# Vision block: positions and bias as a 17-row product, parameters as rows, patch groupings dealt out anew

**Trace summary.** One profiled execution on the slowest core, in us unless ns is written; L12 is line 12 of the kernel. 1 busy time (PEld: TensorE's weight loads), 2 busy tenths in 40 slices (PEclk: granted clock), 3 DMA queues, 4 the chain that ended last, 5 costly groups with the idle time before them and its releaser, 6 DMA issues.

```text
span 101.9 us, 2800 instructions
## 1 busy us (share of the span) xinstructions
PE 87.2 (86%) x1107; PEld 72.5 (71%) x1107; DVE 73.0 (72%) x187; ACT 46.5 (46%) x107; POOL 55.3 (54%) x77
## 2 busy tenths in 40 slices
PE   4997999797899698889989989999999999878500
PEld 2366899695687557769868549989999999846300
DVE  5838776767568977988877669499449598599320
ACT  0086750042634274398594043993736932333300
POOL 7703219603399999999994640779413425220320
PEclk9999999999999999999999999999999999999995
DMA  2999988949991212120000000000000000110011
GB/s 37 388 340 320 270 123 265 138 156 395 323 323 48 57 39 57 27 48 0 6 0 6 3 0 0 0 0 0 0 0 0 6 3 0 56 47 6 0 51 51
DMA packets 9933, 9.15 MB, mean 90 GB/s; under 512 B 3648, under 2 KB 8896, under 8 KB 9920
## 3 DMA queue, kind: packets, MB, share of 16 engines
q1 hardware_dynamic: 8384, 7.52, 26.5%
q10 hardware_dynamic: 1536, 1.44, 5.0%
HBM read 7.91 MB, written 0.52 MB: 83 GB/s over the span
## 4 chain that ended last, share of the span: by engine, by line
PE 33%; POOL 31%; DVE 14%; issue 6%; ACT 6%; ACTq 4%; POOLq 1%; DVEq 0%
PE bank L351 25%; PE bank L343 6%; POOL w_lo L1360 5%; POOL ternary_space L1392 5%; POOL w_lo L1399 4%; POOL hb_space L1450 3%; DVE early L1176 3%; POOL xhat L1435 3%; POOL xhat L1436 3%; ACTq L780 2%; POOL rstd L1365 2%; ACT early_r L788 2%; ACTq L778 1%; DVE stats L1008 1%; DVE early_r L966 1%
## 5 line engine op out<-in xcount | busy, mean ns | idle before, releaser
L351 PE MATMUL bank<-early_r 128*128 128x256 f32 x88 | 12.4, 289 | 1.6 <-ACT early_r L922 0.9
L351 PEld LDWEIGHTS bank<-early_r 128*128 128x128 f32 x88 | 11.0, 190 | 2.3 <-ACT early_r L922 1.4
L351 PE MATMUL bank<-late_r,w_hi 128*128 128x256 f32 x64 | 11.7, 287 | 0.0
L900 ACT ACTIVATE ff_space<-bank,b1c 128x256 f32<-128x256 f32 x16 | 8.0, 501 | 6.6 <-PE bank L351 6.6
L351 PEld LDWEIGHTS bank<-late_r,w_hi 128*128 128x128 f32 x64 | 9.3, 191 | 0.8 <-issue 0.8
L811 ACT ACTIVATE early<-turned_rows 128x64 f32<-128x64 f32 x16 | 4.1, 255 | 10.7 <-DVE turned_rows L1004 10.5
L453 PEld LDWEIGHTS bank<-AT,early 128*32 128x32 f32 x240 | 4.3, 109 | 6.1 <-ACT early L811 4.3
L453 PE MATMUL bank<-AT,early 128*32 128x64 f32 x240 | 6.4, 224 | 2.4 <-ACT early L811 2.3
L1365 POOL TENSOR_TENSOR rstd<-var,neg_half 128x2 f32<-128x2 f32 (+1 forms) x5 | 3.9, 782 | 8.4 <-DVE var L1018 4.9
L351 PE MATMUL bank<-w_hi,early_r 128*128 128x256 f32 x40 | 8.3, 286 | 0.0
L351 PE MATMUL bank<-proj_in,early 128*128 128x256 f32 x32 | 7.8, 388 | 0.4 <-DVE early L1068 0.4
(11 more groups left out here) (159 smaller groups left out, 232.9 us busy)
## 6 DMA issues: line engine op xcount, KB each, us to landing
ff_space<-in_L_attn_W_dram SPq DMA_DIRECT2D x2, 1024.0 KB, 10.0
early<-in_x_dram SPq DMA_DIRECT2D x3, 512.0 KB, 7.3
early<-in_L_tok_W_dram ACTq DMA_DIRECT2D x3, 256.0 KB, 3.3
x<-in_L_tok_pos_emb_dram ACTq DMA_DIRECT2D x4, 128.0 KB, 9.0
out_dram<-early SPq DMA_DIRECT2D x4, 128.0 KB
cst<-in_consts_dram SPq DMA_DIRECT2D x1, 456.0 KB, 4.6
a_in<-in_L_attn_A_dram SPq DMA_DIRECT2D x1, 256.0 KB, 9.9
proj_in<-in_L_attn_Wb_dram SPq DMA_DIRECT2D x1, 256.0 KB, 10.6
```

The costliest lines, as they stand in the source:

```text
L351: ins = nc.tensor.matmul(dst, lhs[i][a], rhs[i][b], start=first and n == 0, stop=last and n == len(passes) - 1, skip_group_check=check)
L900: ins = nc.scalar.activation(dst, bank[j % 4][:, (j // 4) * D:(j // 4 + 1) * D], ACT.Gelu, bias=b1c[:, j:j + 1])
```

**Timings so far.**

| | before |
|---|---|
| median of 3 runs, us | 104.84 (103.67 to 105.25) |
| profiled execution, its own time, us | 103.65 |
| its span in the trace, us | 101.9 |
| TensorE busy, us (share of the span) | 87.2 (86%) |
| VectorE busy, us | 73.0 (72%) |
| ScalarE busy, us | 46.5 (46%) |
| GpSimd busy, us | 55.3 (54%) |

**Computes.**

```python
p = x.reshape(B, C, NP, PS, NP, PS).transpose(0, 2, 4, 1, 3, 5).reshape(B, NP * NP, 768)
h = einsum('bnf,of->bno', p, W) + b + pos_emb          # 32 x 16 tokens x 256
xn = layernorm(h, ln1_w, ln1_b)
# attention with one key and value head, and a scan over the 16 tokens, both from xn:
#   s = tanh(s @ A.T + xt @ Wb);  y = s @ Wc + Dp * xt
# tokens are mixed by a gate (top 4 of 16 by h @ Wg), then layernorm and a GELU MLP:
x2 = mix(h, attention + scan, gate)
a = x2 + gelu(layernorm(x2, ln2_w, ln2_b) @ W1 + b1) @ W2 + b2
h = layernorm(h + a)
# Hadamard rotation, 4-bit rounding of rows, product with a ternary weight:
out = layernorm(h + quantised(h @ Hadamard) @ ternary(weight).T)
```

**Modification.** Positions and bias no longer come as five broadcast loads of 128 KB each through ScalarE's queue, with GpSimd and VectorE adding them. They come as a 17-row table (16 positions, 1 bias) through GpSimd's queue; GpSimd builds a 17 x 512 selection matrix, and TensorE opens each tile's sum with one f32 product of the two. Moments of the first norm are taken from PSUM, and ScalarE copies the rows to SBUF for later use. The layernorm parameters and b1 are loaded as rows of 128, transposed together on TensorE and copied once by ScalarE. Of the six groupings VectorE now does one, ScalarE two and GpSimd three (before: two, two, two). On TensorE two steps of the second pair's products stand between the transposes. The diff, without its semaphore declarations:

```diff
--- before.py
+++ after.py
@@ -134,14 +134,14 @@
         warm = k_rows[:]
         ternary_space = sb("ternary_space", [P, 2 * C * D])
         wpos, wneg = carve(ternary_space, (C, D), (C, D))
-        tok_b_row = sb("tok_b_row", [P, D])
         turned_rows = sb("turned_rows", [P, 2, C, B])
         had = sb("had", [P, C, D], F32R)
-        ln1w = sb("ln1w", [P, C])
-        ln1b = sb("ln1b", [P, C])
-        ln2w = sb("ln2w", [P, C])
-        ln2b = sb("ln2b", [P, C])
-        b1c = sb("b1c", [P, FJ])
+        param_rows = sb("param_rows", [4 * C + FJ, P])
+        params = sb("params", [P, 4 * C + FJ])
+        ln1w, ln1b, ln2w, ln2b = [params[:, i * C:(i + 1) * C] for i in range(4)]
+        b1c = params[:, 4 * C:]
+        token_sel = sb("token_sel", [T + 1, R])
+        token_bias = sb("token_bias", [T + 1, D])
         wg_row = sb("wg_row", [P, D])
         b2_row = sb("b2_row", [P, D])
         dp_row = sb("dp_row", [P, D])
@@ -296,13 +296,14 @@
             sp.dma_start(cst[:, 0:P], consts[:, 0:P]).then_inc(ld_ident, 16)
             for c in range(CH):
                 sp.dma_start(x_in[:, c], x.rearrange("b c (i r) w -> c b i (r w)", i=NP)[c]).then_inc(ld_x[c], 16)
+            for i, src in enumerate((ln1_w, ln1_b, ln2_w, ln2_b)):
+                sp.dma_start(param_rows[i * C:(i + 1) * C], src.rearrange("(a p) -> a p", p=P)).then_inc(ld_param, 16)
+            sp.dma_start(param_rows[4 * C:], b1.rearrange("(a p) -> a p", p=P)).then_inc(ld_param, 16)
             sp.dma_start(a_in[:], A.rearrange("(a p) n -> p a n", p=P)).then_inc(ld_a, 16)
             sp.dma_start(wb_in[:], Wb.rearrange("(a p) n -> p a n", p=P)).then_inc(ld_wb, 16)
             sp.dma_start(bg_col[:], bg.partition_broadcast(P)).then_inc(ld_gates, 16)
             sp.dma_start(sg_col[:], skip_gate.partition_broadcast(P)).then_inc(ld_gates, 16)
             sp.dma_start(wg_row[:], Wg.rearrange("d a -> (d a)").partition_broadcast(P)).then_inc(ld_gates, 16)
-            for dst, src in ((ln1w, ln1_w), (ln1b, ln1_b), (ln2w, ln2_w), (ln2b, ln2_b)):
-                sp.dma_start(dst[:], src.rearrange("(a p) -> p a", p=P), allow_slow_non_contiguous=True).then_inc(ld_ln, 16)
             for i, src in enumerate((Wk, Wv)):
                 sp.dma_start(wkv_in[:, :, i * HD:(i + 1) * HD], src.rearrange("(a p) n -> p a n", p=P)).then_inc(ld_wkv, 16)
             sp.dma_start(wq_in[:], Wq.rearrange("(a p) n -> p a n", p=P)).then_inc(ld_wq, 16)
@@ -314,7 +315,6 @@
             sp.dma_start(fw_in[:], ffn_w.rearrange("(a p) n -> p a n", p=P)).then_inc(ld_fw, 16)
             sp.wait_ge(unit_T, len(units))
             sp.dma_start(w1_in[:], W1.rearrange("(a p) n -> p a n", p=P)).then_inc(ld_w1, 16)
-            sp.dma_start(b1c[:], b1.rearrange("(a p) -> p a", p=P), allow_slow_non_contiguous=True).then_inc(ld_w1, 16)
             sp.dma_start(w2_in[:], W2.rearrange("(a p) n -> p a n", p=P)).then_inc(ld_w2, 16)
 
             sp.wait_ge(zeros_dve, 2)
@@ -366,12 +366,8 @@
                             k = hf * C + a
                             ins = tr(dst[:, k * P:(k + 1) * P], w_in[:, c, a, hf * P:(hf + 1) * P])
                 else:
-                    if part == 0:
-                        pe.wait_ge(*((x_grouped_dve, 1), (x_grouped_dve, 2), (x_grouped_act, 2))[c])
-                    elif c == 0:
-                        pe.wait_ge(x_grouped_act, 1)
-                    else:
-                        pe.wait_ge(x_grouped_pool, c)
+                    pe.wait_ge(*{(0, 0): (x_grouped_dve, 1), (0, 1): (x_grouped_act, 1), (1, 0): (x_grouped_pool, 1),
+                                 (1, 1): (x_grouped_pool, 2), (2, 0): (x_grouped_pool, 3), (2, 1): (x_grouped_act, 2)}[c, part])
                     for j in range(NP):
                         ins = tr(dst[:, j * P:(j + 1) * P], x_by_patch[:, c, part, j])
                 ins.then_inc(unit_T, 1)
@@ -382,15 +378,22 @@
                 pe.wait_ge(unit_lo, 3 * c + part + 2)
                 for t in (2 * p, 2 * p + 1):
                     ins = product(bank[t][:, 0:D], [(xT_hi[:, k, tile_cols(t)], xT_lo[:, k, tile_cols(t)])],
-                                  [(tokWT_hi[:, k], tokWT_lo[:, k])], first=(k == 0), last=(k == KT - 1))
+                                  [(tokWT_hi[:, k], tokWT_lo[:, k])], first=False, last=(k == KT - 1))
                     if k == KT - 1:
                         ins.then_inc(tok_done, 1)
 
 
+            def token_biases(p):
+                pe.wait_ge(ld_pos, 32)
+                pe.wait_ge(sel_ready, 1)
+                for t in (2 * p, 2 * p + 1):
+                    nc.tensor.matmul(bank[t][:, 0:D], token_sel[:, tile_cols(t)], token_bias[:, :], start=True, stop=False)
+
             def norm1_transposes(p):
 
                 if p == 0:
                     pe.wait_ge(unit_lo, 8)
+                    pe.wait_ge(params_ready, 1)
                 else:
                     pe.wait_ge(unit_lo, 9)
                     pe.wait_ge(a_ready, 1)
@@ -403,7 +406,7 @@
 
             def keep_clock(n):
                 for i in range(n):
-                    nc.tensor.matmul(bank[3][:, :], warm[:, 0:P], warm, start=True, stop=True)
+                    nc.tensor.matmul(bank[7][:, :], warm[:, 0:P], warm, start=True, stop=True)
 
             pe.wait_ge(warm_ready, 1)
             keep_clock(2)
@@ -412,16 +415,23 @@
             keep_clock(1)
             for u in (1, 2, 3):
                 unit_transposes(u)
+            token_biases(0)
+            token_biases(1)
+            unit_transposes(4)
             patch_product(0, 0)
-            unit_transposes(4)
             unit_transposes(5)
             patch_product(1, 0)
+            patch_product(0, 1)
             unit_transposes(6)
+            patch_product(1, 1)
             unit_transposes(7)
+            patch_product(2, 0)
             unit_transposes(8)
-            for k in range(2, KT):
+            for k in range(3, KT):
                 patch_product(k, 0)
-            for k in range(0, KT - 2):
+            pe.wait_ge(ld_param, 80)
+            tr(bank[7][:, 0:4 * C + FJ], param_rows[:, :], ident[0:4 * C + FJ, 0:4 * C + FJ]).then_inc(params_T, 1)
+            for k in range(2, KT - 2):
                 patch_product(k, 1)
 
             pe.wait_ge(ld_a, 16)
@@ -774,21 +784,20 @@
                 src = unit_bank(u)[:, :].rearrange("p (j b i) -> p j i b", j=NP, i=NP)
                 return src, *[v[:, 2 * c + part].rearrange("p (i j b) -> p j i b", i=NP, j=NP) for v in (xT_hi, xT_lo)]
 
-            for c in range(CH):
+            def load_patch_weights(c):
                 act.dma_start(w_in[:, c], tok_W.rearrange("(a p) (c f) -> p c a f", p=P, c=CH)[:, c]).then_inc(ld_w[c], 16)
-            for k in range(TPT):
-                act.dma_start(pos_rows[k * B:(k + 1) * B], tok_pos.rearrange("(t k) d -> k t d", k=TPT)[k]
-                              .partition_broadcast(B)).then_inc(ld_pos, 16)
-            act.dma_start(tok_b_row[:], tok_b.partition_broadcast(P)).then_inc(ld_pos, 16)
-            act.wait_ge(ld_x[0], 16)
-            group_patches(nc.scalar, 0, 1).then_inc(x_grouped_act, 1)
+
+            load_patch_weights(0)
+            load_patch_weights(1)
+            load_patch_weights(2)
             for u in range(len(units)):
                 act.wait_ge(unit_T, u + 1)
                 src, hi, _lo = unit_views(u)
                 nc.scalar.copy(hi, src).then_inc(unit_hi, 1)
-                if u == 5:
-                    act.wait_ge(ld_x[2], 16)
-                    group_patches(nc.scalar, 2, 0).then_inc(x_grouped_act, 1)
+                if u in (0, 5):
+                    c = u // 2
+                    act.wait_ge(ld_x[c], 16)
+                    group_patches(nc.scalar, c, 1).then_inc(x_grouped_act, 1)
 
             def weights_hi(load, n, pairs, done):
                 act.wait_ge(load, n)
@@ -796,7 +805,16 @@
                     ins = nc.scalar.copy(dst, src)
                 ins.then_inc(done, 1)
 
-            act.wait_ge(ld_ln, 64)
+            act.wait_ge(params_T, 1)
+            nc.scalar.copy(params[:, :], bank[7][:, 0:4 * C + FJ]).then_inc(params_ready, 1)
+
+            def token_rows(p):
+                act.wait_ge(var1, p + 1)
+                for t in (2 * p, 2 * p + 1):
+                    nc.scalar.copy(h[:, t], bank[t][:, 0:D]).then_inc(h_ready, 1)
+
+            token_rows(0)
+            act.wait_ge(params_ready, 1)
 
             def norm1(p):
                 act.wait_ge(xhat_T, p + 1)
@@ -828,6 +846,7 @@
             norm1(0)
             act.wait_ge(a_T, 1)
             nc.scalar.copy(AT[:].rearrange("p k n -> p (k n)"), bank[5][:, :]).then_inc(a_ready, 1)
+            token_rows(1)
             tanh_step(0)
             scaled_queries(0, 0)
             tanh_step(1)
@@ -842,11 +861,11 @@
             scaled_queries(1, 1)
             tanh_step(5)
             tanh_step(6)
-            weights_hi(ld_w1, 32, [(w1_hi[:, 0], w1_in[:, 0])], w1_hi_ready)
```

(45 more changed lines are left out.)

**After the run.** Change in run time: +1.9%.

The change makes the kernel slower by about 2 us:

| | before | after |
|---|---|---|
| median, us | 104.25 (103.52 to 105.25) | 107.41 (105.07 to 110.81) |
| ratio | 1 | 1.0191, interval 1.0129 to 1.0253 |
| ratio in a second comparison | 1 | 1.0246, interval 1.0172 to 1.0321 |
| profiled execution, us (span) | 103.65 (101.9) | 109.32 (107.5); in the second comparison 107.13 (105.3) |

The account below looks back on a forecast made before the run. TensorE was taken to bound the kernel up to the first normalisation: 3.6 us added, first pair 2.6 us later, normalised rows 2.1 us later, 0.4 to 0.8 us back, end some 1.2 us later. Forecast 106.0 us, range 104.3 to 107.4.

Parts of the forecast that it names:

- The price of the 17-row products: TensorE's queue ahead of the first pair's end: four f32 products over 256 columns take about 2.1 us.
- The steps brought forward: Two steps of the second pair's products ahead of the first pair's last ones: 1.44 us, nothing won back behind.
- The first pair's end: End of token tiles 0 and 1 on TensorE: some 2.6 us later, with waits of 0.65 and about 0.2 us filled.
- Moments from PSUM: Ahead of the first normalisation: the last addition of positions goes, 0.42 us; normalised rows come about 2.1 us later.
- The two copies by ScalarE: Around the first normalisation: they run beside GpSimd's 0.76 us root.
- The second pair: Its addition goes too and VectorE is freed sooner for the first turned step: 0.4 to 0.8 us back.
- The sum: The scan and GpSimd's long chain, from 27.15 us before, begin some 1.2 us later, and the end with them.
- That x lands sooner, but TensorE isn't waiting for it: At the start: without 640 KB of broadcast loads x can land sooner, but TensorE gains nothing from that.

**Why the prediction was right in direction but short in size, and where a step missed.**

The main cause of the slowdown is what the change puts into TensorE's queue ahead of the end of the first token pair. From the first patch transposes to the start of GpSimd's long chain the kernel took 19.98 us before and 21.50 after. With the four 17-row products left out it took 19.89 us; with the second pair's two product steps put back behind the first pair's, 20.23; with both, 18.80. So the two cost 2.70 us together, and the rest of the change gives 1.18 us back.

- **The price of the 17-row products** was put at 2.1 us, from f32 products of the same width and 128 rows, 0.53 us each. They took 1.92 us in the chain of waits, 0.48 us each, so 17 rows instead of 128 save little. One product of fp32r with as many columns takes 1.43 / 12 = 0.12 us, a quarter. The Trainium skill, page "FP8 and Floating Point Precision", section "TensorE Precision Notes", states that true FP32 takes four passes through the array; the trace agrees. Left out alone, the products shortened the front by 1.61 us; of the other 0.31 us, 0.25 us went into a wait for GpSimd's grouping that shows in their place.
- **The steps brought forward** were put at 1.44 us that are not won back. Twelve such products took 1.43 us in the chain. With the steps put back, the first pair ended 1.43 us sooner, counted from the first patch transposes, and GpSimd's chain started 1.27 us sooner: 0.16 us is lost again behind the pair, where TensorE otherwise waits 1.06 us for the normalised rows and then doesn't wait. The step held but for these 0.16 us.
- **The first pair's end** was forecast 2.6 us later, and came 2.99 us later (19.42 against 16.43). Of that 0.51 us is a later start, which the prediction had not counted. The other 2.48 us are the two additions, 1.92 + 1.43 us, less the waits of 0.65 and 0.18 us that they filled, to 0.04 us; here the mechanism and the size held.
- **Moments from PSUM** were to save 0.42 us of VectorE's addition in the first pair. From the end of the pair to its variance it took 1.09 us after 1.74, so 0.65 us was saved: VectorE now takes the first tile's moments from 19.11 us on, while TensorE still works on the second tile. The two copies by ScalarE (0.65 us) did run beside GpSimd's root (0.75 us).
- **The second pair** was to give back 0.4 to 0.8 us. It gave 0.30: from the pair's last product to the first tanh 1.63 us after 1.93. The prediction saw that VectorE turns the first step sooner, and missed that ScalarE, which must take it up, first makes its two copies. With the copies moved behind the second tanh the stretch was 1.25 us, 0.68 less than before.
- **The sum** was given as some 1.2 us, but the prediction's own terms add up to between 1.5 and 1.9 us. Measured it is 2.48 - 0.65 - 0.30 = 1.53 us, which is the growth of the middle part. That it lies in the range of the terms is partly luck, as the two misses above, the moments and the second pair, nearly offset each other.
- **That x lands sooner, but TensorE isn't waiting for it**, is the step that failed. In every profile of a kernel with the change's two small loads TensorE waits for the first x: 1.16 and 1.60 us in two executions of the changed kernel, 1.52 us in the kernel before with these loads added, and 0.46 to 2.80 us in the others. Nor did x reliably land sooner: VectorE took it up at 6.46 us before, at 6.98 and 8.62 us after, and at 6.26 to 8.46 us in the variants of the changed kernel. Before, its grouping ended at 6.89 us, and TensorE took it up at 7.17 without a wait: a margin of 0.28 us, which the landing need only miss.

The second cause is that landing. With the two small loads through GpSimd's queue and the selection matrix added to the kernel before, it took 1.0069 times as long (1.0014 to 1.0124), and in its one profile only the start was later. 1.5 us of TensorE's queue and 0.7 us of the start make 2.2 us, or 2.1% of 104.25, beside measured ratios of 1.0191 and 1.0246. So the forecast of 106.0 us, 1.2 us above before, had the direction right and the size too small. That the loads hold up x is likely but not shown, and how they would do so stays open. The Trainium skill, page "DMA: Bandwidth & Descriptors", section "Issuing engines are not separate DMA queues", states that loads of all issuing engines run on the same 16 DMA engines and interleave; the ratio is in keeping with that, but no run here shows the interleaving. The landing also wanders by itself: in the kernel before with only the products added, x was grouped from 8.25 us, without those loads. The fastest executions of the changed kernel in its two comparisons, 105.07 and 106.5 us, lie 1.43 us apart, and the two starts read from its profiles 1.42 us (7.68 and 9.10); that one comes from the other isn't shown, as each comparison has one profile.

**What to carry to other kernels.**

Work moved off a vector engine onto the engine that bounds the stretch has to be priced by that engine's own rows: here a product of 17 rows cost nearly as much as one of 128 (0.48 and 0.53 us), and an f32 one four times an fp32r one (0.48 and 0.12 us). Products brought forward to fill waits only help where they stand in waits; ahead of the group whose end releases the next stage they delayed that end by their full 1.43 us, of which only 0.16 us came back. And a span cut into parts at fixed events (data landed, front done, end) tells an instruction cost of a tenth of a microsecond from a landing that wanders by two. The events must be the same on both sides: the end of one tile's products is not the end of the pair's.

**What was unexpected of the hardware.**

The first x load of 512 KB, issued at the same time (1.2 us) in every kernel, was taken up by VectorE anywhere from 6.26 to 8.62 us, in one and the same changed kernel at 6.98 and 8.62 us. Where that load gates TensorE, as it does after the change, the start of a single profile can be off by 1.42 us, 1.4% of the time, for this reason alone.
